# A two-layer graph, mixer and expert kernel: where 32 small matmul banks run, when the first expert gate starts, and the order of the down products

**Profile.** The page is one execution under the profiler, slowest core; times in us unless marked ns, Lnnn a source line. Parts: engine busy times, 40 slices in busy tenths (PEclk is TensorE's granted clock), DMA queues, the critical chain, the costliest instruction groups (busy, mean ns, idle before and its releaser), DMA issues.

```text
span 3198.9 us, 53160 instructions
## 1 busy us (share of the span) xinstructions
PE 2999.4 (94%) x22248; PEld 2759.8 (86%) x22248; DVE 2004.4 (63%) x3529; ACT 1286.5 (40%) x2208; POOL 455.2 (14%) x328
## 2 busy tenths in 40 slices
PE   6999999999999899999779999999999999979997
PEld 6998898379986788889679999999999999968887
DVE  7986477977885744444366665676355753656665
ACT  4463055444421233433244444544134521425554
POOL 1034443444000112120100000000000000002222
PEclk9999999999999989999989999999999999989999
DMA  8322112123045646664551101462322333248997
GB/s 277 103 59 44 1 17 58 1 55 82 1 115 185 199 132 166 189 167 130 148 145 46 44 28 43 118 158 80 93 81 67 101 81 107 91 133 236 263 263 213
DMA packets 280544, 361.71 MB, mean 113 GB/s; under 512 B 41283, under 2 KB 239465, under 8 KB 278614
## 3 DMA queue, kind: packets, MB, share of 16 engines
q1 hardware_dynamic: 188137, 228.87, 23.6%
q0 software_dynamic: 43312, 77.14, 12.2%
q10 hardware_dynamic: 48829, 51.86, 5.6%
HBM read 273.01 MB, written 84.79 MB: 112 GB/s over the span
## 4 chain that ended last, share of the span: by engine, by line
PE 86%; DVE 7%; issue 2%; ACT 2%; DMA 1%; SPq 0%; ACTq 0%; POOL 0%; DVEq 0%; POOLq 0%
PE PV L504 18%; PE PV L505 17%; PE PV L506 17%; PE PV L648 6%; PE PS L504 3%; PE PS L506 3%; PE PS L505 3%; PE PV L918 3%; DVE b L2127 1%; PE PA L685 1%; PE PV L824 1%; PE PA L839 1%; PE PS L839 1%; PE PV L864 1%; PE PA L879 1%
## 5 line engine op out<-in xcount | busy, mean ns | idle before, releaser
L504 PE MATMUL PV<-WH,b_split 128*125 128x256 f32 (+2 forms) x4028 | 1169.6, 290 | 57.0 <-DVE b_split L1827 36.0
L505 PE MATMUL PV<-WH,b_split 128*125 128x256 f32 (+2 forms) x4028 | 1155.3, 287 | 2.9 <-issue 2.9
L506 PE MATMUL PV<-WH,b_split 128*125 128x256 f32 (+2 forms) x4028 | 1154.5, 287 | 0.0
L1827 DVE TENSOR_TENSOR b_split<-b,b_split 128x500 fp32r<-128x500 f32 x1040 | 687.7, 676 | 420.9 <-ACT b_split L1408 411.1
L1408 ACT CAST b_split<-b 128x500 fp32r<-128x500 f32 x1040 | 627.0, 613 | 734.9 <-PE PV L506 711.1
L504 PEld LDWEIGHTS PV<-WH,b_split 128*125 128x125 f32 (+2 forms) x4028 | 749.9, 186 | 80.6 <-issue 35.1
L505 PEld LDWEIGHTS PV<-WH,b_split 128*125 128x125 f32 (+2 forms) x4028 | 752.8, 187 | 13.1 <-issue 3.3
L506 PEld LDWEIGHTS PV<-WH,b_split 128*125 128x125 f32 (+2 forms) x4028 | 749.9, 186 | 11.2
L1816 DVE TENSOR_TENSOR WH<-WS,WH 128x1024 fp32r<-128x1024 f32 x292 | 344.3, 1220 | 117.2 <-ACT WH L1398 116.1
L1398 ACT CAST WH<-WS 128x1024 fp32r<-128x1024 f32 x292 | 291.7, 1051 | 158.0 <-PE PV L648 142.9
L1305 POOL DMA_INDIRECT at_d<-ecnt,eidx x168 | 274.1, 1632 | 388.9 <-DMA at_d<-ecnt,eidx 356.9
(11 more groups left out here) (295 smaller groups left out, 3567.2 us busy)
## 6 DMA issues: line engine op xcount, KB each, us to landing
WS<-in_L_ffn_w SPq DMA_DIRECT2D x46, 1024.0 KB, 7.7
WH<-at_d SPq DMA_DIRECT2D x15, 1093.8 KB
WS<-in_L_ffn_gate_w SPq DMA_DIRECT2D x16, 1024.0 KB, 6.7
WS<-in_L_ffn_up_w SPq DMA_DIRECT2D x16, 1024.0 KB, 7.0
WS<-in_L_ffn_down_w SPq DMA_DIRECT2D x16, 1024.0 KB, 5.2
b<-key_d POOLq DMA_DIRECT2D x4, 2560.0 KB, 9.2
WS<-in_L_mix_Wv SPq DMA_DIRECT2D x8, 1024.0 KB, 11.5
WS<-in_L_mix_Wo SPq DMA_DIRECT2D x8, 1024.0 KB, 7.3
```

The source lines that it names most:

```text
L504: pe.matmul(o, a[0], b[0], start=start, stop=False, **kw)
L505: pe.matmul(o, a[0], b[1], start=False, stop=False, **kw)
L506: return pe.matmul(o, a[1], b[0], start=False, stop=stop, **kw)
L1827: ve.tensor_tensor(lo, src, hi.bitcast(F32), ALU.subtract).then_inc(xl_done, 1)
```

**Starting point.**

- median of 3 runs: 3197.41 us (3196.58 to 3201.71)
- the profiled execution: 3200.76 us
- its span in the trace: 3198.9 us
- TensorE matmul (PE) busy: 2999.4 us, 94%
- VectorE (DVE) busy: 2004.4 us, 63%
- ScalarE (ACT) busy: 1286.5 us, 40%
- GpSimd (POOL) busy: 455.2 us, 14%
- mean memory traffic: 113 GB/s
- PE's share of the chain that ended last: 86%

**Reference program.**

```python
# layer 0 experts: 8 experts, hidden size 512, capacity 391 rows each
top_g, tok_idx = jax.lax.top_k(gates.T, cap)
xe = x[tok_idx]
h = jax.nn.silu(jnp.einsum('ech,ehi->eci', xe, gate_w)) * jnp.einsum('ech,ehi->eci', xe, up_w)
ye = jnp.einsum('eci,eih->ech', h, down_w) * top_g[..., None]
out = jnp.zeros_like(x).at[tok_idx.reshape(-1)].add(ye.reshape(-1, H))
...
# layer 1 mixer: projections q and k, each followed by a small matrix P per head
q = split_heads(x @ Wq.T + bq)
k = split_heads(x @ Wk.T + bk)
proj = jnp.einsum('bhsd,hmd->bhsm', t, P)      # t is q or k
...
# layer 1 experts: 8 experts, hidden size 256, two per row
h12 = jnp.einsum('btd,ehd->bteh', x, w12)
h1, h2 = (h12[..., :H], h12[..., H:])
hidden = jax.nn.silu(h1) * h2
expert_out = jnp.einsum('bteh,edh->bted', hidden, w3)
```

**Patch.**

- The 32 joined banks are spread otherwise: 6 while the gates are formed, 3 between the groups of gate transposes, 13 (was 18) between the 20 rank products, 6 (was 8) while VectorE forms the one-hot columns, then 1 behind the product that gives the row numbers and 3 behind the product that gives the weights.
- The three banks of joined biases go behind the experts of layer 0.
- The loads of Wk that the joined banks read are issued behind the stores of the last rows (before: ahead of them); the load of P comes ahead of them.
- The second weight unit of the experts (up of expert 0) is split during the joined banks, and the load of the third unit is issued ahead of the joined stores.
- The first gate product of each layer no longer waits for all eight turned banks: it goes bank by bank, both of its halves at once (`turned_gate`).
- The down product of layer 1 runs over the first part of the contraction for all four banks, and then over the second (`down_rows`); in layer 0 only the first bank waits part by part.

The diff, without the hunks that give VectorE's `gate` the same argument `ready` as ScalarE's:

```diff
-            def row_tokens(layer):
+            def row_tokens(layer, between=None):
 
...
                 mm.then_inc(v_full, 1)
+                if between:
+                    between()
                 bank = v.take(pe)
...
 
+                def turned_gate(full):
+
+                    xeT = ffn_xeT(layer, 0)
+                    wid, turned = full * r, tr.n
+                    banks = []
+                    for m in range(2):
+                        banks.append(s.take(pe))
+                        gate_at[layer, m] = s.n
+                        turn_bank(0, m)
+                    u = unit("split")
+                    w = [h.rearrange("p (k n) -> p k n", k=KD) for h in unit_parts(u)]
+                    for k in range(KD):
+                        pe.wait_ge(t_free, turned + k + 1)
+                        for m in range(2):
+                            mm = three(banks[m][:, 0:wid], [h[:, k, m * P:(m + 1) * P] for h in w],
+                                       [xeT[:, a, k, 0:wid] for a in range(2)], k == 0, k == KD - 1)
+                            if k == KD - 1:
+                                mm.then_inc(s_full, 1)
+                        if k + 2 < KD:
+                            turn_bank(0, k + 2)
+                    u.end = (s_full, s.n)
+                    for m in range(2):
+                        for k in ffn_turns(layer, 0, 0, m):
+                            turn_bank(1, k)
+
                 def first_gate(b, full):
+                    if b == 0:
+                        turned_gate(full)
+                        return
                     pe.wait_ge(t_free, gather_end[layer, b][1])
                     project(b, 0, 0, full)
 
+                def down_unit():
+                    u = unit("split")
+                    return u, [h.rearrange("p (k n) -> p k n", k=mt) for h in unit_parts(u)]
+
+                def down_bank():
+                    j = len(y_at)
+                    ring = (v, s)[j % 2]
+                    bank = ring.take(pe)
+                    y_at[j] = ring.n
+                    return ring, bank
+
+                def down_rows(b):
+
+                    u, w = down_unit()
+                    banks = []
+                    for k in range(mt):
+                        pe.wait_ge(hl_done, hidden_base + mt * b + k + 1)
+                        for n in range(2 * tiles):
+                            if k == 0:
+                                banks.append(down_bank())
+                            ring, bank = banks[n]
+                            t, n0 = n // 2, n % 2 * HALF
+                            mm = three(bank[0:r, :], [hT[:, a, k, t * r:(t + 1) * r] for a in range(2)],
+                                       [h[:, k, n0:n0 + HALF] for h in w], k == 0, k == mt - 1)
+                            if k == mt - 1:
+                                mm.then_inc(ring.full, 1)
+                    u.end = (ring.full, ring.n)
+
                 def down(b, full):
-                    pe.wait_ge(hl_done, hidden_base + mt * (b + 1))
-                    dcols = UNIT // mt
-                    for nd in range(D // dcols):
-                        u = unit("split")
-                        w = [h.rearrange("p (k n) -> p k n", k=mt) for h in unit_parts(u)]
-                        for t in range(tiles):
-                            for n0 in range(0, dcols, HALF):
-                                j = len(y_at)
-                                ring = (v, s)[j % 2]
-                                bank = ring.take(pe)
-                                for k in range(mt if t < full else 1):
-                                    if t >= full:
-                                        mm = pe.matmul(bank[0:r, :], hT[:, 0, 0, 0:r], w[0][:, 0, n0:n0 + HALF],
-                                                       start=True, stop=True)
-                                        continue
-                                    mm = three(bank[0:r, :], [hT[:, a, k, t * r:(t + 1) * r] for a in range(2)],
-                                               [h[:, k, n0:n0 + HALF] for h in w], k == 0, k == mt - 1)
-                                mm.then_inc(ring.full, 1)
-                                y_at[j] = ring.n
+                    if layer == 1:
+                        down_rows(b)
+                        return
+                    for n in range(2 * tiles):
+                        nd, t = divmod(n, tiles)
+                        if t == 0:
+                            u, w = down_unit()
+                        ring, bank = down_bank()
+                        for k in range(mt if t < full else 1):
+                            if n == 0:
+                                pe.wait_ge(hl_done, hidden_base + mt * b + k + 1)
+                            if t >= full:
+                                mm = pe.matmul(bank[0:r, :], hT[:, 0, 0, 0:r], w[0][:, 0, :], start=True, stop=True)
+                                continue
+                            mm = three(bank[0:r, :], [hT[:, a, k, t * r:(t + 1) * r] for a in range(2)],
+                                       [h[:, k, :] for h in w], k == 0, k == mt - 1)
+                        mm.then_inc(ring.full, 1)
                         u.end = (ring.full, ring.n)
...
                     used = pe.value_load(eblk[0:1, BLK:BLK + 1], min_val=0, max_val=BLK)
-                for k in range(KD):
-                    turn_bank(0, k)
 
...
                     mm.then_inc(v_full, 1)
+                joined(6 + a)
 
...
                 mm.then_inc(rank_full, 1)
-                if n % 10 != 9:
-                    joined(6 + n - n // 10)
+                for m in range(9 + 13 * n // 20, 9 + 13 * (n + 1) // 20):
+                    joined(m)
             pe.wait_ge(rank_used, rank_ops[2 * NT - 1])
-            for n in range(24, JOINED):
+            for n in range(22, 28):
                 joined(n)
+            row_tokens(0, lambda: joined(28))
+            for n in range(29, JOINED):
+                joined(n)
+            pe.wait_ge(jw_copied, JOINED)
+            experts(0)
             joined_biases()
-            row_tokens(0)
-            pe.wait_ge(jw_copied, JOINED + 3)
-            experts(0)
 
...
                     spread(sp, acc[layer][i * R:(i + 1) * R, :], rows((B3, B1)[layer])[:, i, :], acc_init[layer])
-                if layer == 0 and b == NB - 2:
+                if layer == 0 and b == NB - 1:
+                    sp.dma_start(pbd, A["L1_mix_P"]).then_inc(p1_in, 16)
                     sp.wait_ge(v_full, mark["agg0"])
                     for pr in range(KD):
                         sp.dma_start(natural(pr), A["L1_mix_Wk"][pr * P:(pr + 1) * P, :]).then_inc(nat_in[pr], 16)
-                if layer == 0 and b == NB - 1:
-                    sp.dma_start(pbd, A["L1_mix_P"]).then_inc(p1_in, 16)
 
...
                         sp.dma_start(natural(j), A["L1_mix_Wq"][j * P:(j + 1) * P, :]).then_inc(nat_in[j], 16)
-                sp.wait_ge(jw_copied, JOINED + 2)
-                sp.dma_start(pb_d, pb_row).then_inc(pb_st, 16)
 
...
             store_normed(0, NB - 1)
+            square(gate_w[0], 1)
             store_joined()
             for e in range(E):
                 if e:
                     square(up_w[e], 0)
-                square(gate_w[e], 1)
+                    square(gate_w[e], 1)
                 square(up_w[e], 1)
...
                 if q == 2:
+                    sp.wait_ge(jw_copied, JOINED + 2)
+                    sp.dma_start(pb_d, pb_row).then_inc(pb_st, 16)
                     sp.wait_ge(rt_full, 1)
...
                 gather(0)
+                if layer == 0:
+                    pool.wait_ge(jw_full, JOINED)
                 gather(1)
...
 
-                def gate(b, mh):
-                    next_unit()
+                def gate(b, mh, ready=False):
+                    if not ready:
+                        next_unit()
                     for m in range(2):
...
                     if layer == 1 or b == 0:
-                        gate(b, 0)
+                        gate(b, 0, layer == 0)
                     up_(b, 0)
...
                 j, half = divmod(n, 2)
+                if n == 6:
+                    next_unit()
                 act.wait_ge(jw_full, n + 1)
                 if half == 0 and j >= JRING:
                     act.wait_ge(jw_st[j % JRING], 16 * (j // JRING))
                 act.copy(joined_stage(j)[:, half * HALF:(half + 1) * HALF], PA[:, half, :]).then_inc(jw_copied, 1)
+            for slot in range(JRING):
+                act.wait_ge(jw_st[slot], 16 * (2 * KD // JRING))
+            experts(0)
             for half in range(2):
                 act.wait_ge(jw_full, JOINED + half + 1)
                 act.copy(pb_row[:, half * HALF:(half + 1) * HALF], PA[0:1, half, :]).then_inc(jw_copied, 1)
             act.wait_ge(jw_full, JOINED + 3)
             act.copy(bcol[:, 1, :], PA[:, 0, 1:2 * KD:2]).then_inc(jw_copied, 1)
-            for slot in range(JRING):
```

(7 more changed lines are left out.)

**Estimate beforehand.** TensorE was taken as the bound nearly everywhere. The start's 4.3 + 3 + 3.5 - 2 = about 9 us and 12 us for the down products made 21 us, some lost again: 3177 us, range 3168 to 3188 us.

**Outcome.** About level: a run takes 0.32% less time than it did.

| | before | after |
|---|---|---|
| median of 7 runs | 3200.31 us | 3188.24 us (3185.33 to 3191.73) |
| ratio | | 0.9968, interval 0.9958 to 0.9977 |
| span of the profiled execution | 3198.9 us | 3189.8 us |
| PE busy | 2999.4 us | 2999.3 us |

The change is faster by 0.32%, about 10 us, half of the 21 us that were forecast. A second measurement of the changed kernel gave 0.9970 (0.9958 to 0.9982). TensorE's busy time is the same to 0.1 us, so the 9.1 us by which the span is shorter are idle time.

The account below looks back on a forecast made before the run.

Parts of the forecast that it names:

- the down products of layer 1: Down products: TensorE's 16.4 us of waits for the last hidden part should go, traffic taking some back; 12 us gain.
- the start of layer 0's experts: From the joined banks to the first up product of layer 0: 4.3 + 3 + 3.5 - 2, about 9 us gain.
- the early gather: Start of layer 0's experts: with six banks in the wait, row numbers start near 1100 and the gather 4.3 us earlier.
- the early split of the up weights: Start of layer 0's experts: the 3.5 us wait for the up weights goes, as they are split early.
- Gate bank by bank: Start of layer 0's experts: the gate, bank by bank, overlaps the turning; 3 us gain, half-speed products eating part.
- Late loads and joined stores: Start of layer 0's experts: joined banks wait for loads issued late, or stores hold up ScalarE; 2 us against.

Follow-up runs that it names:

- the start alone: The changed kernel with the down products as before, so only the start of layer 0's experts, joined banks and loads change: 3204.30 us beside 3198.40 us, ratio 1.0015.

**Why the prediction was wrong.**

The prediction gave 3177 us, from 12 us for the down products of layer 1 and 9 us for the start of layer 0's experts. The kernel took 3188.24 us, 0.32% less than before (0.23 to 0.42%), so that the direction was right and the gain half of the forecast. The whole of the gain comes from the down products; the start of the experts, forecast as nearly half of it, is by itself no gain but a loss of 0.15% (0.05 to 0.25%). The terms of the start that failed are the early gather (4.3 us) and the early split of the up weights (3.5 us): both counted on a wait to end with the event that the profile names, and TensorE's own reads and a branch stood there.

**The down products: right in mechanism and, within its spread, in size.** The forecast was that TensorE's wait of about 1 us in each block, for the last hidden part, goes when the first part is multiplied for all four banks first, and that traffic takes some of it back, 12 us in all. The experts of layer 1 take 323.2 us instead of 334.2 in the trace, and 321.5 us in the kernel with the new order alone; the wait of 14.6 us for VectorE is gone there, and 3.3 us of waits in front of the next gates have come in its place (1.6 us with the new order alone). With this part alone the kernel ran at 0.9937 of the time before (0.9921 to 0.9954), which is 20 us, and the difference between the whole change and the start alone is 0.45%, 14 us. Traffic took back little of it.

**The early gather (4.3 us forecast): it happened and brought about 1 us.** The gather started 5.8 us earlier in absolute time, and its rows were there by 1112 us. But the first bank was turned at 1121.21 us, against 1119.07 before; counted from the last neighbour product that is 103.2 us instead of 104.5. The cause is TensorE's own program flow. Eight reads of the numbers of chosen rows stand in front of the first turned bank. Before, 40 products of the weights stood right ahead of them and the rows were in flight, and only 2.8 us of idle time stood there, put down to the gather; that the reads ran while those products were still queued is how I read it, as no row shows them. Now the program waits first until the last joined bank is copied, with nothing queued behind it, and then the reads take 7.3 us in the open. With the reads spread over the rank products the same gap was 0.7 us, in one run. The forecast took the gather's landing for the only thing ahead of the turning, since it was the one that came last before.

**The early split of the up weights (3.5 us): there was no such wait.** The profile before puts 3.5 us in front of the first up product down to VectorE's split. These are its lines, with the loads that are issued when a split has freed its place:

```profile
1128.58 2.36 DVE L1816 TENSOR_TENSOR WH<-WS,WH 128x1024 fp32r<-128x1024 f32 x2 [0.48 <-ACT WH L1398]
...
1130.97 0.37 SPq L1084 DMA_DIRECT2D WS<-in_L_ffn_up_w  x1
...
1141.40 2.36 DVE L1816 TENSOR_TENSOR WH<-WS,WH 128x1024 fp32r<-128x1024 f32 x2 [0.38 <-ACT WH L1398]
...
1143.35 0.67 PE L504 MATMUL PV<-b_split,WH 128*128 128x392 f32 x1 [3.48 <-DVE WH L1816]
...
1143.79 0.37 SPq L1084 DMA_DIRECT2D WS<-in_L_ffn_gate_w  x1
```

The product waits in the program for both halves of its own unit, and a load takes the place of the unit two before it: the second load of up weights, the fourth unit, follows the first of these splits, and that of the next expert's gate weights, the fifth, follows the second. The split that the profile names lasts until 1141.40 + 2.36 = 1143.76 us, after the product has started, and is that of the third unit; the up weights are the second, and their split was over at 1128.58 + 2.36 = 1130.94 us, 12 us ahead of the product. So nothing could be won by splitting them earlier. What the product waited for is the branch on the number of rows: without that branch in the first block, it followed the turned bank at once, and that kernel ran at 0.9921 of the time before (0.9901 to 0.9942), against 0.9968 for the changed kernel; it also lacks two more branches of that block and the code for three row tiles. With the branch the changed kernel waits 4.9 us there, 5.4 in its second profile, and the kernel before 3.5 us; why it is longer now stays open.

The Trainium skill, in "Runtime: NRT & Kernel Launch", section "Instruction fetch mechanics", says that a taken branch leaves the sequential prefetch, and that when its target is not in the two pages held it stalls until the target's page of instructions has been fetched. The trace agrees: in each of the seven profiles with this branch one packet of the instruction queue (0.02 MB) moves inside the wait, 2 to 3.5 us before the up product starts, while over the whole span such packets come every 16 us on average; without the branch there is none from 1128 to 1144 us. The profile doesn't say which engine a packet is for, so that it is this branch's fetch is inferred.

**Gate bank by bank (3 us): right where it acts, and taken back behind it.** From the first turned bank to the start of the last product of the first gate it takes 14.7 us (1121.21 to 1135.87) instead of 20.1 (1119.07 to 1139.17), and 16.2 us in the second profile and with the start alone. That is 3.9 to 5.4 us (less about 0.6 us for two turned banks of the next block, which lay inside the old stretch). From there to the first up product it then takes 8.3 us (8.8 in the second profile) instead of 4.2: three turned banks of the next block (before: one) and a wait of 1.8 us for VectorE's split now lie there, and the wait at the branch is longer by 1.4 us or more. So the start as a whole is worth -1.3 - 5.4 + 4.1 = -2.6 us up to the first up product in one profile, and -1.1 - 3.9 + 4.6 = -0.4 us in the other.

**Late loads and joined stores (2 us against): the loads cost more, and returned it.** With the loads of Wk behind the row stores TensorE waited 3.4 us for them and then took 8.5 us instead of 5.8 for six banks, 6 us in all. With the loads put back ahead of the stores, a wait of 3.7 us and a slower score product (5.99 against 3.55 us) came back instead. The balance is 0.8 us in favour of the change, hardly more than the spread of the profiles. That the joined stores hold up ScalarE was seen only when the reads had been moved away: it then waited 5.9 us for them. In the changed kernel this wait is hidden behind the reads.

**What the prediction had nothing for.** The changed kernel reaches the last neighbour product of layer 0 at 1018.0 us in one profile and at 1018.6 in the other, the kernel before at 1014.6; TensorE's code up to there is the same. About 2.4 of these us come between 410 and 547 us. There the granted clock is lower, 0.91 instead of 0.96 from 520 to 560 us, and it is 0.96 instead of 1.00 from 2320 to 2360 us; but it isn't clear that this is the cause. The kernel with the start alone shows the same two numbers and is only 1.0 us late. The kernel with the down products alone has those of before, and so has the changed kernel without the branches of the first block. With the reads moved, or the loads put back, the first stretch has 0.96 and the second 0.91. And over the whole span the mean granted clock is 0.970 before and 0.971 after. From the first up product to the experts of layer 1 it takes 1.1 us more than before in one profile of the whole change, 1.9 us less in the other, and 2.3 us more with the start alone. In the trace of the start alone the sum is +1.0 up to the last neighbour product, -0.3 to the first up product, +2.3 behind it, 0 in layer 1, together the 2.9 us by which its span is longer. So the traces show why the start gains next to nothing; what makes it a loss of 0.15% in the timed runs (4.8 us) stays open. The worth of the down products is not settled to better than 14 to 20 us either: they were timed alone on another chip than the second measurement of the whole change, and the profiled execution, the slowest of its four, is 12 us shorter than before.

**What to carry to other kernels.**

The name that a profile gives a wait is inferred. Before such a wait is counted as a gain, check that the named event belongs to what the waiting instruction needs and ends before it starts. Where it does, look for what else stands between the two instructions in that engine's program, above all reads of registers and branches, which no row shows: they come out as soon as the named releaser is made early. Put such reads where the engine has work queued, and don't place a wait that drains the queue in front of them. And where a product waits for its last operand part in every block, ordering the products so that all banks use the first part first takes most of the wait away at no cost in work.

**What the runs showed of the hardware.**

- Eight reads of on-chip numbers into TensorE's registers, with nothing queued, were worth 7.3 - 0.7 = 6.6 us, about 0.8 us each.
- A branch on such a number, in front of a product with all its operands ready, cost 4.9 to 5.9 us in five profiles of changed kernels and 3.5 us in the two with the old start, and none where it was left out. One packet of instructions moved in each of these seven waits.
- In the changed kernel the products behind that branch follow one another every 0.33 us, against 0.18 us for the same shape in the gate product ahead of it: the granted clock is 0.50 from 1144.15 to 1146.90 us and 1.00 from 1128 to 1136 us, that is 1.2 against 2.4 GHz. It isn't the branch's doing alone, as without the branch the clock is 0.52 from 1134.4 to 1137.8 us.
- Two profiles of the same program agree on the granted clock of a stretch. Between kernels it differs in stretches of unchanged code (0.91 or 0.96 from 520 to 560 us), and what decides it stays open.
